# Eight tiles of local attention beside a state-space scan: another order of projections, units and scans, and one product for the last chunk of units

### What does this kernel compute?

```python
# ssm: 512 channels, 16 states, a scan over 512 tokens
h = exp(dt * a_n) * h + mean_dt * B_n * xa        # for each n of 16
y += h * C_n
# each of 2 attention layers, tiles of 128 tokens
q, k, v = split(shift_token(x) @ wqkv)            # 8 heads of 64
q = l2norm(q) * q_scale; k = l2norm(k) * k_scale  # norm clipped at 1e-12
q, k = rotary_xpos(q, k)
x = x + softmax(window(q k^T)) v @ wo             # window: own tile and the one before
h = layernorm(shift_token(x)) @ w1 + b1           # 2 x 682 hidden units
a, g = split(h)
x = x + (a * gelu(g)) @ w2 + b2
```

### Which lines change?

- In tiles with two tiles behind them, the next tile's products come in the order v, q, k instead of q, v, k; the first two keep q, k, v. VectorE's rotation of q moves behind the weighing at point A in those tiles, and ScalarE takes the values first.
- VectorE forms the first bank of gated units ahead of the scans at point C, the other two behind them as before.
- The units are cut 128, 128, 128, 128, 106 and 64. Of the last chunk, the 64 values and the 64 gates lie side by side in `w1`, so one product of 128 columns gives both.
- ScalarE's normalised rows come after the decays at point C; before, they came after those at B.
- TensorE's row product of point D stands behind the next tile's scores.
- The floor under the sums of squares is a maximum with a constant held beside them.

```diff
-LAST = HID - (UC - 1) * P
+SIDES = P // 2
+UNITS = [P] * (UC - 2) + [HID - (UC - 2) * P - SIDES, SIDES]
+UNIT_AT = [sum(UNITS[:f]) for f in range(UC)]
...
+    w1 = np.concatenate([w1[:, :, 0:HID], w1[:, :, HID + UNIT_AT[UC - 1]:], w1[:, :, HID:HID + UNIT_AT[UC - 1]]], 2)
...
+def names_in_order(g):
+    return "qkv" if keys_first(g) else "vqk"
...
                 for i in range(2):
                     f = 2 * b + i
-                    m = P if f < UC - 1 else LAST
-                    for side, at in enumerate((HID, 0)):
+                    at, m = UNIT_AT[f], UNITS[f]
+                    if f == UC - 1:
                         for c in range(HC):
-                            last = mm(bank[0:m, side, i, :], w1[l][:, c, at + f * P:at + f * P + m], nT[:, c, :],
+                            last = mm(bank[:, 1, i, :], w1[l][:, c, at:at + 2 * m], nT[:, c, :], c == 0, c == HC - 1)
+                        continue
+                    for side, first in enumerate((HID + SIDES, 0)):
+                        for c in range(HC):
+                            last = mm(bank[0:m, side, i, :], w1[l][:, c, first + at:first + at + m], nT[:, c, :],
                                       c == 0, c == HC - 1)
...
@@ TensorE, one tile
             scores(l, t)
+            if g:
+                ssm_row(ATT[g - 1] + ("D",))
+            names = names_in_order(g)
             if ahead:
-                project(*ahead, "q")
+                project(*ahead, names[0])
             turn_p(l, t, range(2))
             if ahead:
-                project(*ahead, "k" if keys_first(g) else "v")
+                project(*ahead, names[1])
             turn_p(l, t, range(2, PAIRS))
             if ahead:
-                project(*ahead, "v" if keys_first(g) else "k")
+                project(*ahead, names[2])
...
             attend_out(l, t)
-            ssm_row((l, t, "D"))
+        ssm_row(ATT[-1] + ("D",))
...
@@ ScalarE, one tile
-            if ahead:
+            if keys_first(g):
                 square(*ahead, 0)
+            elif ahead:
+                values(*ahead)
             take(0)
             take(1)
-            if keys_first(g):
-                square(*ahead, 1)
-            elif ahead:
-                values(*ahead)
+            if ahead:
+                square(*ahead, 1 if keys_first(g) else 0)
...
             decays((l, t, "B"))
-            if 0 < g < TILES - 1:
+            if g == 1:
                 normal_rows(*ATT[g - 1])
...
             decays((l, t, "C"))
+            if ahead and g > 1:
+                normal_rows(*ATT[g - 1])
...
@@ VectorE, one tile
-            nc.vector.tensor_scalar(ssq[:], ssq[:], 1e-24, None, ALU.max).then_inc(ssq_ready, 1)
+            nc.vector.tensor_reduce(floored[:], ssq[:], AX, ALU.max).then_inc(ssq_ready, 1)
...
-            if ahead:
+            if keys_first(g):
                 rotate(*ahead, 0)
-            if keys_first(g):
                 rotate(*ahead, 1)
                 least_squares(*ahead)
             weigh_states((l, t, "A"))
             if 0 < g < TILES - 1:
                 norm_starts(*ATT[g - 1])
+            if ahead and not keys_first(g):
+                rotate(*ahead, 0)
             scans((l, t, "B"))
...
+            if behind(g):
+                hidden(*behind(g), 0)
             scans((l, t, "C"))
             if behind(g):
-                for b in range(HIDDEN_BANKS):
+                for b in range(1, HIDDEN_BANKS):
                     hidden(*behind(g), b)
```

More of the change, by code:

```diff
@@ L136, in opening_layouts @@
     columns["ln_g"], columns["ln_b"] = vector("L0_ffn_ln_g"), vector("L0_ffn_ln_b")
-    b1 = np.zeros((DEPTH * 2, UC * P), np.float32)
-    b1[:, 0:HID] = np.asarray(inputs.pop("L0_ffn_b1")).reshape(DEPTH * 2, HID)
+    b1, b1_given = np.zeros((DEPTH, 2, UC * P), np.float32), np.asarray(inputs.pop("L0_ffn_b1")).reshape(DEPTH, 2, HID)
+    for f, (start, units) in enumerate(zip(UNIT_AT, UNITS)):
+        for side in range(2):
+            at = f * P + (SIDES if side and f == UC - 1 else 0)
+            b1[:, side, at:at + units] = b1_given[:, side, start:start + units]
     columns["b1"] = b1.reshape(-1, P).T
@@ L147, in opening_layouts @@
         steps_w[32 * i:32 * i + DTR] = dt_w[:, i * P:(i + 1) * P]
-    return {"opening_columns": np.concatenate([columns[name] for name in COLUMN_AT], 1).astype(np.float32),
+    w1 = np.asarray(inputs.pop("L0_ffn_w1"))
+    w1 = np.concatenate([w1[:, :, 0:HID], w1[:, :, HID + UNIT_AT[UC - 1]:], w1[:, :, HID:HID + UNIT_AT[UC - 1]]], 2)
+    return {"ffn_w1": w1, "opening_columns": np.concatenate([columns[name] for name in COLUMN_AT], 1).astype(np.float32),
             "rates_w": rates_w.reshape(IC, P, RATE_ROWS).transpose(1, 0, 2).reshape(P, -1), "steps_w": steps_w}
@@ L315, in block_products @@
         out += [(("s", l, t, p), "act") for p in range(PAIRS)]
-        out += [(("q",) + ahead, "dve")] if ahead else []
-        out += [(("pT", l, t, p), "act") for p in range(2)]
-        others = [(("v",) + ahead, "act"), (("k",) + ahead, "dve")] if ahead else []
-        if keys_first(g):
-            others.reverse()
-        out += others[0:1] + [(("pT", l, t, p), "act") for p in range(2, PAIRS)] + others[1:]
+        others = [((name,) + ahead, "act" if name == "v" else "dve") for name in names_in_order(g)] if ahead else []
+        out += others[0:1] + [(("pT", l, t, p), "act") for p in range(2)]
+        out += others[1:2] + [(("pT", l, t, p), "act") for p in range(2, PAIRS)] + others[2:]
         out += hidden(*behind(g)) if behind(g) else []
@@ L396, in stage_one @@
     away = sb("away", [P, NT])
-    ssq = sb("ssq", [P, 2, NH])
+    ssq = sb("ssq", [P, 2, NH, 2])
+    floored = sb("floored", [P, 2, NH])
     rnorm = sb("rnorm", [P, 2, NH])
@@ L495, in stage_one @@
         loads[f"ffn{l}"] = [
[L496 to L499, removed]
+            (w1[l][:], wide(w["ffn_w1"][l])),
+            (w2[l][:, 0:UC - 2], wide(w["L0_ffn_w2"][l, 0:(UC - 2) * P])),
+            (w2[l][0:UNITS[UC - 2], UC - 2], w["L0_ffn_w2"][l, UNIT_AT[UC - 2]:UNIT_AT[UC - 1]]),
+            (w2[l][0:SIDES, UC - 1], w["L0_ffn_w2"][l, UNIT_AT[UC - 1]:HID]),
+            (w2[l][SIDES:SIDES + 1, UC - 1], w["L0_ffn_b2"][l:l + 1]),
         ]
@@ L506, in stage_one @@
     loads["ssm_rates"] = [(bcr_w[:].rearrange("p c n -> p (c n)"), w["rates_w"]), (dt_w[:], w["steps_w"])]
-    loads["ssm_out"] = [(out_w[:], wide(w["L0_attn_out_w"])), (w2[1][LAST + 1:LAST + 2, UC - 1], w["L0_attn_out_b"].unsqueeze(0))]
+    loads["ssm_out"] = [(out_w[:], wide(w["L0_attn_out_w"])), (w2[1][SIDES + 1:SIDES + 2, UC - 1], w["L0_attn_out_b"].unsqueeze(0))]
     AT_ONCE = ("x", "ident", "columns", "ssm_in", "qkv0", "ssm_rates", "rope", "window")
@@ L785, in ffn_down @@
             for f in range(UC):
-                m = P if f < UC - 1 else LAST + 1 + l
+                m = UNITS[f] if f < UC - 1 else SIDES + 1 + l
                 if f % 2 == 0:
@@ L923, in inverse_norms @@
             roots[0] += 1
-            run(rnorm[:], ssq[:], ACT.Ln, scale=NORM_SCALE * NORM_SCALE).then_inc(logs_ready, 1)
+            run(rnorm[:], floored[:], ACT.Ln, scale=NORM_SCALE * NORM_SCALE).then_inc(logs_ready, 1)
             act.wait_ge(logs_ready, roots[0])
@@ L1096, in ffn_gates @@
             for f in range(UC):
-                m = P if f < UC - 1 else LAST
+                side, rows = (1, slice(SIDES, P)) if f == UC - 1 else (0, slice(0, UNITS[f]))
                 at = (2 * l + 1) * UC + f
                 src = FB.filled(act, ("h", l, t, f // 2)).rearrange("p (s i t) -> p s i t", s=2, i=2)
-                run(gl[0:m, f, :], src[0:m, 0, f % 2, :], ACT.Gelu, bias=cols["b1"][0:m, at:at + 1]).then_inc(gelu_ready, 1)
+                run(gl[rows, f, :], src[rows, side, f % 2, :], ACT.Gelu, bias=cols["b1"][rows, at:at + 1])\
+                    .then_inc(gelu_ready, 1)
         tables.hold(ACT.Exp)
@@ L1285, in square_sums @@
             dve.wait_ge(sq_ready, 2 * (l * NT + t) + i + 1)
-            nc.vector.reduce_sum(ssq[:, i, :], sq[:, i, :].rearrange("p (h d) -> p h d", h=NH), AX)\
+            nc.vector.reduce_sum(ssq[:, i, :, 0], sq[:, i, :].rearrange("p (h d) -> p h d", h=NH), AX)\
                 .then_inc(sums_ready, 1)
@@ L1383, in hidden @@
                 f = 2 * b + i
-                m = P if f < UC - 1 else LAST
+                m = UNITS[f]
+                gates = slice(SIDES, P) if f == UC - 1 else slice(0, m)
                 at = 2 * l * UC + f
@@ L1387, in hidden @@
                     out=u[0:m, f, :], in0=bank[0:m, 1, i, :], scalar=cols["b1"][0:m, at:at + 1],
-                    in1=gl[0:m, f, :], op0=ALU.add, op1=ALU.mult)
+                    in1=gl[gates, f, :], op0=ALU.add, op1=ALU.mult)
             last.then_inc(FB.emptied_sem["dve"], 1)
@@ L1395, in _ @@
         dve.memset(zeros[:], 0.0)
-        dve.memset(u[32:64, UC - 1, :], 1.0)
+        dve.memset(u[SIDES:SIDES + 32, UC - 1, :], 1.0)
+        dve.memset(ssq[:, :, :, 1:2], 1e-24)
```

### Where does the old version spend its time?

The page is one execution under the profiler, slowest core; times in us unless marked ns, Lnnn a source line. Parts: engine busy times, 40 slices in busy tenths (PEclk is TensorE's granted clock), DMA queues, the critical chain, the costliest instruction groups (busy, mean ns, idle before and its releaser), DMA issues.

```text
span 430.3 us, 6428 instructions; the slowest of 8 cores (424.4 to 430.5 us)
## 1 busy us (share of the span) xinstructions
PE 399.4 (93%) x2300; PEld 263.6 (61%) x2300; DVE 291.8 (68%) x491; ACT 258.5 (60%) x594; POOL 238.3 (55%) x133
## 2 busy tenths in 40 slices
PE   8979879769999889999999999999999999899997
PEld 3423445537758567685868877445444457687776
DVE  5663588799899998988989697810655035844541
ACT  1768566668778795877969787433374433623312
POOL 0383195786697989969799995400132014240520
PEclk9997989999999999999999999999999999999999
DMA  7510104415043450011266583000000000000000
GB/s 229 173 50 1 53 24 89 169 37 173 8 131 93 143 164 16 28 26 37 44 152 161 163 253 98 1 2 0 0 0 2 0 1 2 0 2 14 14 0 24
DMA packets 17109, 27.67 MB, mean 64 GB/s; under 512 B 1895, under 2 KB 11942, under 8 KB 17078
## 3 DMA queue, kind: packets, MB, share of 16 engines
q1 hardware_dynamic: 17078, 27.27, 22.6%
HBM read 25.66 MB, written 0.56 MB: 61 GB/s over the span
## 4 chain that ended last, share of the span: by engine, by line
PE 72%; DVE 15%; ACT 6%; issue 4%; POOL 2%; DVEq 0%; ACTq 0%
PE ps L1766 34%; PE ps L600 32%; DVE one_st L1223 5%; PE ps L609 3%; DVE one_y L1181 2%; ACT one_sm L869 2%; PE ps L723 2%; PE ps L1774 1%; DVE one_nmax L1299 1%; POOL one_qk L1456 1%; DVE one_st L1141 1%; DVE one_qk L1141 1%; DVE one_scratch L1141 1%; DVE one_ssq L1286 1%; ACT one_scratch L869 1%
## 5 line engine op out<-in xcount | busy, mean ns | idle before, releaser
L1471 POOL TENSOR_TENSOR one_st<-one_brow,one_xa 128x1024 f32<-128x1024 f32 x32 | 75.2, 2357 | 13.0 <-DMA one_brow<-rows_b 9.2
L1223 DVE TENSOR_TENSOR_SCAN one_st<-ps,one_st 128x512 f32<-128x512 f32 x64 | 74.6, 1207 | 1.6 <-ACT ps L869 1.6
L1486 POOL TENSOR_TENSOR one_y<-one_y,one_st 128x1024 f32<-128x1024 f32 x29 | 68.4, 2361 | 1.9 <-DVE one_st L1141 1.9
L600 PE MATMUL ps<-one_wqkv,one_hT 128*128 128x512 f32 x96 | 48.7, 634 | 4.0 <-ACT one_sm L869 4.0
L600 PE MATMUL ps<-one_hid,one_w 128*128 128x128 f32 (+1 forms) x384 | 45.4, 276 | 1.1 <-ACT one_hid L869 0.9
L600 PEld LDWEIGHTS ps<-one_hid,one_w 128*128 128x128 f32 (+1 forms) x384 | 43.5, 179 | 4.4 <-issue 1.7
L869 ACT ACTIVATE ps<-one_dt 128x512 f32<-128x512 f32 x64 | 36.6, 605 | 7.1 <-DVE one_st L1223 7.1
L869 ACT ACTIVATE one_sm<-ps,one_nmax 128x256 f32<-128x256 f32 (+1 forms) x64 | 27.7, 459 | 15.1 <-DVE one_nmax L1299 15.1
L243 ACT ACT_TABLE_LOAD x26 | 33.4, 1283 | 5.5 <-PE ps L1766 3.9
L1141 DVE TENSOR_TENSOR one_st<-one_st,ps 128x1024 f32<-128x1024 f32 x29 | 35.0, 1210 | 0.1
L2185 POOL TENSOR_TENSOR two_ogg<-two_og,two_gate 128x512 f32<-128x512 f32 x8 | 11.9, 1499 | 38.1 <-DVE two_og L2029 38.1
(11 more groups left out here) (222 smaller groups left out, 847.8 us busy)
## 6 DMA issues: line engine op xcount, KB each, us to landing
one_brow<-rows_b SPq DMA_DIRECT2D x16, 256.0 KB, 4.5
one_wqkv<-in_L_ffn_wqkv SPq DMA_DIRECT2D x2, 1536.0 KB, 10.9
one_w<-in_L_ffn_w SPq DMA_DIRECT2D x2, 1364.0 KB
one_w<-in_L_ffn_w SPq DMA_DIRECT2D x2, 640.0 KB
one_in_w<-in_L_attn_in_w SPq DMA_DIRECT2D x1, 1024.0 KB, 8.0
one_wo<-in_L_ffn_wo SPq DMA_DIRECT2D x2, 512.0 KB, 4.8
two_wq<-in_L_attn_Wq SPq DMA_DIRECT2D x1, 1024.0 KB, 8.5
two_w1t<-in_W_turned SPq DMA_DIRECT2D x1, 1024.0 KB, 12.6
```

The costliest lines, as they stand in the source:

```text
L600: return pe.matmul(out, lhsT, rhs, start=first, stop=last)
L1223: nc.vector.tensor_tensor_scan(s, decay[:, i % 2, :], s, 0.0, ALU.mult, ALU.add).then_inc(scanned, 1)
L1471: nc.gpsimd.tensor_tensor(st[:, slot:slot + 2, :], row, xa[:, 2 * half:2 * half + 2, :], ALU.mult)\
L1486: nc.gpsimd.tensor_tensor(rows, rows, st[:, slot:slot + 2, :], ALU.add).then_inc(y_added, 1)
```

### What were the times without the change?

| what | before |
|---|---|
| median of 3 runs | 433.1 us |
| the profiled execution's own time | 432.44 us |
| span of its slowest cores | 430.3 and 430.5 us |
| TensorE (PE) busy | 399.4 us, 93% |
| VectorE (DVE) busy | 291.8 us, 68% |
| ScalarE (ACT) busy | 258.5 us, 60% |
| GpSimd (POOL) busy | 238.3 us, 55% |
| chain that ended last | PE 72%, DVE 15%, ACT 6% |

### What was expected?

TensorE was taken to bound the loop from the third attention tile on. 1.0 us for each of five tiles and 0.3 us behind the loop make 5.3 us: 433.1 - 5.3 = 427.8 us, range 424.8 to 432.0.

### Did it help?

The kernel now needs 0.88% less time.

| what | before | after |
|---|---|---|
| median of 6 runs | 433.07 us (432.03 to 433.43) | 428.23 us (427.42 to 429.20) |
| ratio, 95% interval | | 0.9912 (0.9885 to 0.9940) |
| the profiled execution's own time | 432.44 us | 427.42 us |
| span of its slowest core | 430.5 us | 425.6 us |
| TensorE busy | 399.4 us | 395.3 us |

What follows compares the result with a forecast made beforehand.

Steps and rivals of the forecast that it cites:

- TensorE bounds the loop, and each of five tiles gives 1.0 us of a possible 1.36 us.: Third to seventh attention tile: TensorE sets the pace; 1.36 us a tile could go, 1.0 us counted for each.
- VectorE as the reason why not all would arrive: Loop tiles: VectorE has 23.9 us of work a tile, so 1.36 us less leaves it only 0.8 us idle.
- The single product for the last chunk takes 0.47 us from each of eight tiles.: Hidden layer on TensorE: 4 of 48 matmul records disappear, 0.47 us in each of eight tiles.
- v ahead of q removes the 0.60 us wait for q's bank.: TensorE ahead of third and fourth turned pairs: bank holds v, which ScalarE empties early; 0.60 us a tile goes.
- The row product behind the scores fills the 0.29 us wait there.: TensorE behind the scores: row product moved from the tile's end fills a wait, 0.29 us a tile.
- The normalised rows behind the gates bring the norms earlier, so that GpSimd can bear a delay.: GpSimd waits 2.70 us for the inverse norms; moving ScalarE's rows brings these earlier; no gain of its own priced.
- 0.3 us behind the loop, nothing in the eighth tile.: After the seventh tile: hidden layers behind the loop give 0.3 us; the eighth tile, not run by TensorE alone, nothing.
- The rival of a late k rotation: VectorE's new order delays k's rotation and GpSimd's scaling; about 1.4 us wait a tile against 1.0 saved, 435 us; slower 0.09.

### Why was the prediction right in its time and partly wrong in its reasons?

**The main cause.** The kernel became 4.8 us faster (433.07 to 428.23 us), most of it because the attention tiles of the loop became shorter: the fourth to seventh tile went from 103.65 to 99.9 us together, the seventh alone from 25.98 to 25.12 us. Most of that comes from the order of the work: with the order alone, old chunk and old floor, the four took 100.7 us. Inside the order one piece carries the rest. ScalarE's two instructions for the normalised rows, 0.9 us, moved out from in front of the Gelu table load; put back there, with all else of the change kept, they returned the four tiles to 103.4 us and the kernel to 1.0006 times its old time.

**"TensorE bounds the loop, and each of five tiles gives 1.0 us of a possible 1.36 us."** About right for the fourth, sixth and seventh, 0.86 to 0.88 us each, and for the fifth, 1.0 to 1.2 us. TensorE was in fact 1.33 us ahead by the attention product, and gave 0.78 us back, nearly all in one wait of 0.72 us for VectorE's gated units. The forecast named VectorE as the reason why not all would arrive, and from 100 to 225 us VectorE now has as much to do as TensorE, 118.6 against 118.4 us.

**The third tile was the fifth of the five, and on the slowest core it gave nothing.** Its 1.0 us came as 0.8 us on three cores (26.12 to 25.32 us) and not at all on the other five, the slowest among them: TensorE's granted clock stood at 0.50 there for about 7 us around the tile's start. Before the change that happened on one core of eight. In the traces of all the kernels such a drop came between 76 and 96 us on 41 of 50 cores of kernels with the new order of work, whole or with one part put back, and on 4 of 28 cores of kernels with the old one. At the end of the second tile TensorE now waits 1.91 us in one piece ahead of the third tile's scores, on all eight cores, where before a wait of 1.30 us ended with the row product; whether that longer wait brings the drop was not tried.

**"The single product for the last chunk takes 0.47 us from each of eight tiles."** This step failed. The products did get shorter, 5.63 to 5.13 us, but most of it did not reach the tile. With this part alone the four tiles took 103.3 us at full clock, 0.1 us less for each: in the seventh tile TensorE then waited 1.20 us for the gated units, since the old floor ahead of them on VectorE waited for GpSimd. With the new floor in place and the old order, the same chunk saved 0.3 us a tile (102.0 to 100.8 us for the four), and within the whole change 0.1 us. The prediction had priced work on the busiest engine at its full length and not asked which hand-off came behind it.

**"v ahead of q removes the 0.60 us wait for q's bank."** The wait went, and q projected first brought it back and made steady tiles 0.55 us longer. The size was right; the reason was wider than the wait. Without the wait k's product also comes earlier, and with it ScalarE's square of k and the gates: with q first, VectorE waited for the gates 5.3 us in four tiles instead of 2.7 us.

**"The row product behind the scores fills the 0.29 us wait there."** It fills it, but 0.04 us of it came through. The next projection starts 0.26 us behind the maxima before and after, so the gain had to come at the tile's end, where the row product no longer stands; and from the turned q and k to the next maxima TensorE took 6.45 us before and 6.41 us after, as its weights for the output product now wait 0.21 us for VectorE.

**"The normalised rows behind the gates bring the norms earlier, so that GpSimd can bear a delay."** GpSimd's wait fell from 2.70 to 1.40 us, but nothing hung on it: GpSimd's scaled q and k were ready 1.1 us before TensorE turned them. The prediction gave this move no time of its own, and with it put back 3.5 of the 3.75 us are lost. What it missed is that the new order makes VectorE wait for ScalarE's gates (0.68 us in a tile, none in a steady tile before), so that whatever stands ahead of them on ScalarE, an engine busy for 61% of the span, is on the path. In the old order the place of the normalised rows did not stand in the way: the new chunk and the new floor saved 2.9 us there with these rows still ahead of the gates.

**The first gated bank ahead of the scans** had no price either. Put back behind them it made the four tiles 0.6 us longer, but the kernel's time no longer (425.96 to 428.51 us, ratio 0.9884), so nothing shows that the kernel needs it.

**The new floor under the sums of squares** was not priced. The old instruction, a tensor_scalar of 128x16 elements, took 0.16 us when GpSimd was idle and up to 1.54 us when it was not. With the new floor alone the kernel took 0.9962 times its old time, most of it from one tile (25.47 to 24.10 us). It overlaps with the new order: put back in the changed kernel it cost the four tiles 0.15 us on six cores; two others were 1.5 us longer, but their clock fell to 0.50 in the fifth tile, and a core with the same waits at full clock took no more than the six.

**"0.3 us behind the loop, nothing in the eighth tile."** Not to be seen: this stretch took 208.1 to 209.5 us before and 208.4 to 209.9 us after.

That 4.8 us came out against 5.3 us is in part luck. The chunk and the row product, 0.76 us of the 1.36 us, brought little, and the normalised rows and the floor, which had no price, stood in for them. The third tile, 1.0 us of the 5.3 us, brought nothing on the slowest core; between the slowest cores of the two profiled executions 0.7 us came instead from the opening, where nothing was forecast, and 0.4 us from behind the loop, and in both stretches cores of one execution differ by more than that. The rival of a late k rotation did not come: it began 0.25 us later in its tile (9.84 against 9.59 us), and GpSimd had that much to spare.

What stays open: the row product of point D was never changed by itself, the normalised rows' move was not tried on the kernel before, and the clock's drop ahead of the third tile was not taken apart.

### What carries over to other kernels?

Where three engines are each busy for about nine tenths of a loop, price a saving by the next hand-off behind it, not by its length on the busiest engine; here 0.5 us of matmul a tile was worth 0.1 us alone, 0.3 us beside the new floor in the old order, and 0.1 us within the whole change. Parts of a reordering are neither additive nor ordered by size: order alone took 2.9 us, chunk with floor 2.9 us, both together 3.75 us, and one small piece put back undid nearly all. Measure such a kernel by the distance of repeated events in its loop, which agreed to some hundredths of a microsecond, while the kernel's time moved by several microseconds with the clock. And look at the granted clock inside a tile before reading its length: a drop of 3.4 us made a tile 1.4 us longer on some cores and looked like the cost of an instruction.

### What did the runs show of the hardware that was not expected?

A small VectorE instruction can wait for GpSimd. The floor, a tensor_scalar from SBUF to SBUF, took 0.16 to 0.17 us when GpSimd was idle, and 0.33, 0.67, 0.82, 1.09, 1.54 and 1.62 us when GpSimd was inside one of its 2.36 us instructions, and each time ended within 0.05 us of that instruction's end. The tensor_reduce in its place took 0.17 to 0.18 us throughout, and tensor_scalars of 128x1 elements took 0.14 to 0.15 us with GpSimd at work. The Trainium skill, "Advanced Engine Details and Errata", section "VectorE Performance Modes", says that the second SBUF port of VectorE is shared with GpSimd and that two-port instructions and GpSimd's "will interfere/block eachother". The wait of this tensor_scalar agrees with that; no run here shows in which mode it ran.

What a drop of TensorE's clock costs depends on where it falls. Around the third tile's start, a drop to 0.50 of about 7 us made that tile 0.8 us longer; in the fifth tile, one of 3.4 us, with TensorE busy all through it, made it 1.4 us longer. Each of these drops began within about 1 us of the end of a wait of TensorE: of 1.91 us ahead of the third tile, of 1.65 us and of 2.43 us in the fifth tile of two kernels, and one behind the loop within a wait of 2.9 us. The wait alone does not decide: on two cores of the same execution the same wait of 2.4 us in the fifth tile was followed by full clock, and so was that of 1.91 us on three cores of the changed kernel.
